# Layer norm between the stages of a graph transformer in three staggered column blocks

## The diff under test

`norm_stage` does the same arithmetic in blocks of 418 columns. Every operation of VectorE and ScalarE becomes three, one per block; the matmuls are the same in number and shape. Each engine's list is written out in a staggered order: a later block's first steps stand ahead of an earlier block's last ones. The semaphores count blocks (mean, variance, root, inverse) or chunks of a block (centred, squared). The buffer of squares `s` now holds all six chunks of two blocks (2 x 6 x 418 columns, where it held 2 x 1254), so only block 2's squares wait, for the variance of block 0.

```diff
--- before.py
+++ after.py
@@ -737,50 +737,79 @@
 
 def norm_stage(k, name):
 
+
     nc, ps = k.nc, k.ps
     mean, cen, sq, var, eps, root, rec = (k.sem(f"{name}_{x}") for x in
                                           ("mean", "centred", "squared", "var", "eps", "root", "inverse"))
     with ExitStack() as ctx:
-        s = k.sb(f"{name}_sq", [P, 2, TP], ctx=ctx)
-        r = k.sb(f"{name}_r", [P, TP], ctx=ctx)
-        r3 = r[:].rearrange("p (c n) -> p c n", c=CH)
+        s = k.sb(f"{name}_sq", [P, 2, FC, CW], ctx=ctx)
+        r = k.sb(f"{name}_r", [P, CH, CW], ctx=ctx)
         with nc.Block(no_gpsimd_drain=True) as block:
             @block.tensor
             def _(pe):
-                for f in range(FC):
-                    for c in range(CH):
+                def means(c):
+                    for f in range(FC):
                         mm = nc.tensor.matmul(ps[:, c, 0:CW], k.avg[:], k.xT[:, f, cols(c)], start=(f == 0), stop=(f == FC - 1))
-                mm.then_inc(mean, 1)
-                for f in range(FC):
-                    pe.wait_ge(sq, f + 1)
-                    for c in range(CH):
-                        mm = nc.tensor.matmul(ps[:, 3 + c, 0:CW], k.avg[:], s[:, f % 2, cols(c)], start=(f == 0), stop=(f == FC - 1))
+                    mm.then_inc(mean, 1)
+
+                def variances(c):
+                    for f in range(FC):
+                        pe.wait_ge(sq, FC * c + f + 1)
+                        mm = nc.tensor.matmul(ps[:, 3 + c, 0:CW], k.avg[:], s[:, c % 2, f, :], start=(f == 0), stop=(f == FC - 1))
                     mm.then_inc(var, 1)
+                means(0)
+                means(1)
+                variances(0)
+                means(2)
+                variances(1)
+                variances(2)
 
             @block.vector
             def _(dve):
-                dve.wait_ge(mean, 1)
-                for f in range(FC):
-                    nc.vector.tensor_tensor(k.nT[:, f, :].rearrange("p (c n) -> p c n", c=CH),
-                                            k.xT[:, f, :].rearrange("p (c n) -> p c n", c=CH), ps[:, 0:CH, 0:CW],
-                                            ALU.subtract).then_inc(cen, 1)
-                dve.wait_ge(var, FC)
-                nc.vector.tensor_scalar(r3, ps[:, 3:6, 0:CW], EPS, None, ALU.add).then_inc(eps, 1)
-                dve.wait_ge(root, 1)
-                nc.vector.reciprocal(r[:], r[:]).then_inc(rec, 1)
-                dve.wait_ge(rec, 1)
-                for f in range(FC):
-                    nc.vector.tensor_tensor(k.nT[:, f, :], k.nT[:, f, :], r[:], ALU.mult)
+                def centre(c, fs):
+                    if 0 in fs:
+                        dve.wait_ge(mean, c + 1)
+                    for f in fs:
+                        nc.vector.tensor_tensor(k.nT[:, f, cols(c)], k.xT[:, f, cols(c)], ps[:, c, 0:CW], ALU.subtract).then_inc(cen, 1)
+
+                def spread(c):
+                    dve.wait_ge(var, c + 1)
+                    nc.vector.tensor_scalar(r[:, c, :], ps[:, 3 + c, 0:CW], EPS, None, ALU.add).then_inc(eps, 1)
+
+                def scale(c):
+                    dve.wait_ge(root, c + 1)
+                    nc.vector.reciprocal(r[:, c, :], r[:, c, :]).then_inc(rec, 1)
+                    dve.wait_ge(rec, c + 1)
+                    for f in range(FC):
+                        nc.vector.tensor_tensor(k.nT[:, f, cols(c)], k.nT[:, f, cols(c)], r[:, c, :], ALU.mult)
+                centre(0, range(FC))
+                centre(1, range(FC))
+                spread(0)
+                centre(2, range(FC))
+                scale(0)
+                spread(1)
+                spread(2)
+                scale(1)
+                scale(2)
 
             @block.scalar
             def _(act):
-                for f in range(FC):
-                    act.wait_ge(cen, f + 1)
-                    if f >= 2:
-                        act.wait_ge(var, f - 1)
-                    nc.scalar.activation(s[:, f % 2, :], k.nT[:, f, :], ACT.Square).then_inc(sq, 1)
-                act.wait_ge(eps, 1)
-                nc.scalar.activation(r[:], r[:], ACT.Sqrt).then_inc(root, 1)
+                def squares(c):
+                    for f in range(FC):
+                        act.wait_ge(cen, FC * c + f + 1)
+                        if c >= 2:
+                            act.wait_ge(var, c - 1)
+                        nc.scalar.activation(s[:, c % 2, f, :], k.nT[:, f, cols(c)], ACT.Square).then_inc(sq, 1)
+
+                def roots(c):
+                    act.wait_ge(eps, c + 1)
+                    nc.scalar.activation(r[:, c, :], r[:, c, :], ACT.Sqrt).then_inc(root, 1)
+                squares(0)
+                squares(1)
+                roots(0)
+                squares(2)
+                roots(1)
+                roots(2)
 
 
 def router_stage(k, name, E, rw_dram, rb_dram, renormalise, comb_dram, NG):
```

## The program it belongs to

```python
def _layernorm(x, axis=-1, eps=1e-05):
    m = jnp.mean(x, axis=axis, keepdims=True)
    v = jnp.var(x, axis=axis, keepdims=True)
    return (x - m) / jnp.sqrt(v + eps)

xn = _layernorm(x)
x = x + L0_gnn(xn) + L0_linear_attention(xn)
x = x + L0_experts(_layernorm(x))        # 8 experts, 2 per node
xn = _layernorm(x)
x = x + L1_graph_attention(xn) + L1_flow_attention(xn)
x = x + L1_experts(_layernorm(x))        # 16 experts, 2 per node, one shared
```

## Baseline

| | us |
|---|---|
| median of 3 runs | 3583.74 |
| lowest and highest run | 3577.38, 3588.89 |
| the profiled execution | 3586.41 |
| its span in the trace | 3584.6 |

### Profiler output for the unedited kernel

How to read it: one execution, slowest core, us unless ns; L and a number is a source line. 1 busy time by engine, 2 the same in 40 slices (tenths; PEclk the granted TensorE clock), 3 DMA queues, 4 the chain that set the end, 5 groups by cost and what they waited for, 6 DMA issues and landing times. The chain is left out here.

```text
span 3584.6 us, 32335 instructions
## 1 busy us (share of the span) xinstructions
PE 2857.5 (80%) x12086; PEld 2117.3 (59%) x12086; DVE 1539.8 (43%) x2325; ACT 809.5 (23%) x1117; POOL 259.9 (7%) x251
## 2 busy tenths in 40 slices
PE   4998687989449956999899769995972976928884
PEld 2564355578449934966587535553972536727773
DVE  2214886332425434123227068883126533215554
ACT  1000012020125502211222234442102111014451
POOL 0000000000110020000000033330002200020002
PEclk9999898999569957988799989996985986969996
DMA  4400002120078631100113121103211001066664
GB/s 158 166 14 14 3 17 81 68 96 1 17 255 285 224 96 67 32 18 12 61 62 122 65 85 61 61 30 106 67 54 48 0 1 53 1 182 223 234 214 152
DMA packets 110467, 314.12 MB, mean 88 GB/s; under 512 B 40860, under 2 KB 50741, under 8 KB 101156
## 3 DMA queue, kind: packets, MB, share of 16 engines
q1 hardware_dynamic: 70572, 224.26, 18.1%
q10 hardware_dynamic: 21856, 57.43, 4.3%
q0 software_dynamic: 17920, 30.81, 3.2%
HBM read 215.33 MB, written 97.05 MB: 87 GB/s over the span
## 5 line engine op out<-in xcount | busy, mean ns | idle before, releaser
L2021 PE MATMUL ps<-g_p,g_h 125*128 125x418 f32 x960 | 341.8, 516 | 50.3 <-DMA g_h<-h_projected 50.3
L2021 PEld LDWEIGHTS ps<-g_p,g_h 125*128 125x128 f32 x960 | 182.8, 191 | 207.1 <-issue 156.3
L1043 PE MATMUL ps<-e_wh,e_xh 128*128 128x384 f32 (+1 forms) x600 | 221.0, 368 | 0.5 <-DVE e_wl L1262 0.5
L1043 PE MATMUL ps<-e_wh,e_xl 128*128 128x384 f32 (+1 forms) x600 | 214.7, 358 | 0.0
L1043 PE MATMUL ps<-e_wl,e_xh 128*128 128x384 f32 (+1 forms) x600 | 214.3, 357 | 0.0
L215 PE MATMUL ps<-la_w,normed 128*125 128x384 f32 x480 | 156.6, 490 | 6.7 <-DMA la_w<-in_L_kv 6.7
L1272 DVE TENSOR_TENSOR e_xl<-ps,e_xh 128x768 fp32r<-128x768 f32 x68 | 65.1, 958 | 214.6 <-ACT e_xh L1213 214.6
L1140 PE MATMUL ps<-ident,e_x 128*128 128x128 f32 x408 | 59.1, 284 | 114.1 <-DMA e_x<-expert_rows 114.1
L1043 PE MATMUL ps<-w_hi,h_hi 128*125 128x384 f32 x320 | 114.0, 356 | 42.1 <-DVE w_lo L2609 42.0
L2297 PE MATMUL ps<-g_p,normed 125*128 125x418 f32 x360 | 130.1, 523 | 19.5 <-DVE g_p L2476 19.5
L2112 DVE SCALAR_TENSOR_TENSOR ps<-g_rows,g_logits,normed 125x418 f32<-125x418 f32 x120 | 127.1, 1068 | 33.0 <-DMA g_bias<-in_L_b 15.6
(11 more groups left out here) (413 smaller groups left out, 5825.1 us busy)
## 6 DMA issues: line engine op xcount, KB each, us to landing
e_w<-in_L_experts SPq DMA_DIRECT2D x32, 1152.0 KB, 6.2
e_w<-in_L_experts SPq DMA_DIRECT2D x18, 1536.0 KB, 7.1
e_x<-expert_rows SPq DMA_DIRECT2D x68, 384.0 KB, 5.2
expert_rows<-e_y ACTq DMA_DIRECT2D x68, 384.0 KB, 3.7
expert_rows<-attT ACTq DMA_DIRECT2D x13, 1536.0 KB, 6.6
e_w<-in_L_experts SPq DMA_DIRECT2D x18, 768.0 KB, 5.2
h<-normed SPq DMA_DIRECT2D x48, 209.0 KB, 1.9
h_projected<-gp_h ACTq DMA_DIRECT2D x40, 250.0 KB
```

The costliest lines, as they stand in the source:

```text
L1043: mm = nc.tensor.matmul(out, lhs[a], rhs[b], start=(start and m == 0), stop=(stop and m == 2))
L2021: mm = nc.tensor.matmul(ps[:, f, 0:CW], h_sb[:, i % 2, t, P * f:P * f + P], pr[:, n % 2, t, :], start=(t == 0), stop=(t == TILES - 1))
```

## Forecast, written ahead of the run

Norm stages were taken as relays with engines waiting in turn, 152.06 us together. Overlapping blocks would save 10.38, 10.39 and 11.74 us, 32.5 in all, off the median 3583.74: 3551.2 us, range 3541 to 3564.

## Measured

New time over old: 0.9912, so faster.

The changed kernel takes 3549.22 us (median of 6 runs, 3537.97 to 3560.65); the kernel before, run six times, 3579.82 (3577.38 to 3588.89). The ratio of the means is 0.9912, with a 95% interval of 0.9885 to 0.9939: 31 us or 0.9% faster. The profiled execution took 3540.54 us with a span of 3538.7.

A forecast was written before the change was run, and what follows sets the result against it.

The forecast's parts named there:

- the sum: Norm stage length: mean 2 at 17.19 us, then VectorE's own work to the end, 39.13 us in ln1.
- The 0.6 us of idle time: Sign in each norm stage: VectorE unbroken after 17.2 us except for 0.6 us at the second root.
- The gain per stage: Time saved in each norm stage: 10.38 us in ln1, 10.39 in ln2, 11.74 in ln3, together 32.5.
- the slow start: Start of ln2: TensorE's low clock behind 12.44 idle us stays and costs 2.16 us.
- the slow stretch: TensorE's variances in ln3: 36 passes at 15.96 us behind the 2.83 us gap, expected to go with it.
- the pause: TensorE's 2.83 us gap between means and variances in a norm stage, expected to go.
- the clock of 1.00 and the 39 us: Signs for ln1 and ln3: TensorE's granted clock at 1.00 and a stage length of 39 us.
- my rival for the clock: TensorE's clock falls anyway within the first 48 passes: up to 3.07 us per stage, 9.2 in all, 3560 us; 10%.
- That the blocks do not overlap: Each norm-stage block runs through before the next: 17.2 us per block, 51.7 per stage, 3589 us; 4% with all between.
- Short operations at double cost: VectorE's 24 short operations behind mean 2 take 1.07 us each: slower than before, 3592 us; 3%.
- rule against cutting up: Fixed cost per VectorE operation, so tiles of 512 elements or more; estimated to lengthen the path 0.1 us per stage.
- The 0.56 us: Estimated cost of one 418-column VectorE operation from PSUM by the skill's table, against 0.50 from SBUF.

The follow-up runs named there:

- the run with the filled pause: Kernel before the change, plus four matmuls into an unused PSUM bank in TensorE's 2.83 us pause: 3572.08 us against 3577.95, ratio 0.9982.
- the other three traces of the change: The changed kernel profiled again unaltered, three times, beside the kernel before: 3552.11, 3546.53 and 3549.81 us against 3577.95, 3576.84 and 3572.69.
- the serial versions: The change with blocks issued one after another on each engine (3570.12 us), and that with TensorE also waiting for each block's last scaling (3603.37 us).
- the strictly serial kernel: The change with blocks issued one after another, TensorE also waiting for each block's last scaling: 3603.37 us against 3572.69 for the kernel before, ratio 1.0079.
- the run with POOL's share: The version with the variance steps inside the scalings, two of each block's six scalings moved to POOL: 3537.41 us against 3576.84 for the kernel before.
- the version with the variance steps inside the scalings: The change with block 0's inverse before block 2's centring, block 1's variance step amid block 0's scalings, block 2's after block 1's inverse: 3543.42 us, again 3541.42.

## Afterwards

### Why the prediction was right

**The path.** The steps of the sum, each beside what ln1 of the changed kernel measured, both from TensorE's start: mean 0 seen at 4.44, measured 4.49 (878.10 - 873.61); mean 1 at 8.69, 8.70; variance 0 at 12.94, 12.91; mean 2 at 17.19, 17.12; block 2 centred and the inverse begun at 20.25, 20.13; the second inverse begun at 27.31, 27.16; the end at 39.13, 38.90. Each step is right to 0.25 us or better, the differences being short operations one every 0.50 us where I took 0.51. Of ln1's 10.6 us, 1.7 are the clock, by the run with the filled pause; the rest is the overlap. Adding into one bank and the added waits cost nothing that shows: 24 passes take 8.66, and 23 x 0.354 + 0.51 = 8.65. The 0.6 us of idle time that I named as a sign at the second root were miscounted: `spread(2)` stands in them, as in the sum itself, and 0.12 are left.

**The gain per stage** was forecast at 10.38, 10.39 and 11.74, 32.5 in all. It is 10.61, 11.37 and 10.27, 32.25 in all: right in sum, and by luck in its last digit. Two of its terms were off, by +1.0 in ln2 and -1.5 in ln3, and cancelled. With the other three traces of the change the sum is 30.8 to 31.3. In ln2 the slow start cost 1.39 us in this execution and 2.4 to 2.9 in the other three (its first 24 passes took 11.06 to 11.54 us instead of 8.66), where I took 2.16 from the one trace. In ln3 I took it that the slow stretch goes with the pause. The pause is gone and the filled-pause run shows that it was the cause; but ln3 now has a slow start of 1.7 us, in all four traces of the change, so the clock of 1.00 and the 39 us that I named as signs for ln3 did not come (40.60). That is my rival for the clock in one stage of three: low clock within the first 48 passes, at 1.69 us where I had priced it at up to 3.07 in each stage. Its reason, that the slow second part had nothing to do with the pause, is refuted by the filled pause; why ln3 begins slowly stays open. One reading behind my argument against it was too broad: that the clock drops only behind the pause holds for ln1, but in ln3 before, the granted clock is 0.86 from 2915.0 to 2915.5 and 0.50 from there on, and the variances begin at 2916.00.

In ln1 TensorE kept full clock for as long as it worked (1.00 in three windows). In ln3 it did not: the clock fell from 1.00 to 0.50 within the first us of its work. The Trainium skill (TensorE: Matmul & The Clock Gate, Part 1) says that activity releases the throttle. The rows of ln1 agree, and so do the slow passes behind the pauses of 4.09 and 7.22 us in the serial versions. What I drew from it, that the clock would stay up through the whole unbroken stretch, fails in ln3.

**The rivals.** That the blocks do not overlap is excluded by the timeline, and its price was too low: 51.7 us per stage at full clock, where the strictly serial kernel has 57.8, since its pauses also bring the low clock. That rival as I wrote it (3589) left the clock out; the strictly serial kernel took 3603.37. Short operations at double cost did not come: 0.584 us for the centring and 0.590 for the scaling in the median, 54 of each. They came in the run with POOL's share, at the same width, beside POOL's operations; what makes lines 2112 and 2476 dear was not tested. The Trainium skill's rule against cutting up (VectorE: DVE Perf Modes, the TRN2 errata) does not decide here. Its fixed cost per operation is in the rows: VectorE's busy time over the span grew by 6.7 us, while the time fell by 31. The 0.56 us that I estimated from its table for an operation from PSUM did not come; the centrings followed one another every 0.50 us.

**Where the margin is.** The forecast's centre of 3551 came within 2 us of the median; the scatter of one kernel's runs (3538 to 3561 for the change) is as wide as my whole range. The range was right for the median, and narrow for a single run. I subtracted 32.5 from the median of three runs before, 3583.74; with six runs that median is 3579.82, and the measured difference 30.6.

### What to carry to other kernels

A relay of engines over a wide tile is a chain of whole-tile times. Cut into blocks, it costs the time until the bounding engine gets the last input that it has to wait for (here VectorE, which takes up the mean of block 2 after 17.1 us), and from there that engine's own work. A sum of these two, from rows of the same width, gave the length of ln1 to 0.25 us; in ln2 and ln3 TensorE's clock made it wrong by 1.0 and 1.5. The order of the lists decides the rest: put a step into the time in which its engine waits, then check what now comes too early and has to wait in turn (`spread(2)` took back 1.7 of 2.8 us). And fill or remove TensorE's pauses for a second reason, its clock: here a pause of 2.83 us cost another 1.7 to 3.1 us behind it.

### What the runs showed of the hardware

In these runs POOL's multiplications and VectorE's operations hindered each other where VectorE's had both operands in SBUF, and in the two other cases tried they did not. Beside a subtraction that reads PSUM and SBUF, or an inverse, POOL's multiplications took 0.95 to 0.98 us each, and VectorE's were at their own pace (3.09 us for six, 2.76 for one). Where VectorE's multiplications with two SBUF operands were due beside POOL's, four of them took 3.44 to 3.71 us instead of 2.1, the longest single one 1457 ns, and two of POOL's took 2.31 to 2.65 us. The engine that was second waited: in ln1's block 2 VectorE's first multiplication began 0.10 us ahead of POOL's and kept its 0.60 us, while POOL's took 1.42; each of VectorE's next two began while one of POOL's ran and ended 0.45 us behind the end of that one. The Trainium skill (SBUF — State Buffer, SBUF: two separate sides) says that a VectorE operation with two SBUF inputs and a GpSimd operation that reads SBUF take one shared port pair in turn, each for a whole instruction. The rows agree.

TensorE's clock at the start of a stage was not the same in each execution of one program: ln2, behind 12.44 us of idle time, took 40.31 to 41.78 us in four traces whose operations were otherwise alike, and ln3 began slowly behind 2.36 us in all four traces of the change, and at full clock behind 2.37 and 2.36 us in the one trace of the kernel before and in one of the two traces of the version with the variance steps inside the scalings. What decides it was not settled.
